# A fused tokenizer, mixer and mixture-of-experts block: row-tiled float32, weights spread by DMA, one order list

### Which function is being tuned?

```python
def reference(x, txt, ...):
    h = tokens(x)                       # 2x2 conv, stride 2; softmax attention over the 144 tokens of an image
    h = concatenate([h, txt], axis=1)   # 16 images x 272 tokens x 64, float32
    h = h + mixer(layernorm(h))
    h = h + experts(layernorm(h))
    return h

def mixer(x):
    pos = cumsum(value_p * cos_p) * cos_p + cumsum(value_p * sin_p) * sin_p   # value_p = x @ Wvp + bvp
    key, query = tanh(tanh(x @ Wk1 + bk1) @ Wk2 + bk2) * pi, (same with Wq)
    content = sum over k of (cumsum(cos(key_k) * v) * cos(query_k) + cumsum(sin(key_k) * v) * sin(query_k))
    g = softmax(relu(x @ Wg1 + bg1) @ Wg2 + bg2)
    c = g[0] * pos / sqrt(position) + g[1] * content / sqrt(32 * position)
    return x + (norm(c) * ln_g + ln_b) @ Wo + bo

def experts(x):                          # 8 experts, hidden size 256
    w_dense = softmax of the two largest of x @ Wg + bg, zero elsewhere
    for e in range(8):
        out += w_dense[:, e] * (gelu(x @ W1[e] + b1[e]) @ W2[e] + b2[e])
```

### Which lines change?

- Every product is plain float32. A product over 64 features is a matmul on rows 0 to 63 for one image half and one on rows 64 to 127 for the other, issued in turn, each into its own PSUM bank (hidden, phases, scores, memory, first expert product), or one over 128 rows with a block-diagonal weight (values, content, the two gates). The splits into high and low parts are gone, and so are the zero-padded keys.
- Norms: the mean is subtracted and the scale multiplied by two operations for a whole group, instead of one operation for each block of 64.
- Routing weights of a group go to HBM and come back, spread over the partitions, by eight DMAs; the second bias is added in the same VectorE operation that multiplies the weight in.
- The sine and cosine streams are one operation over both; content's bias and copy are one VectorE operation.
- One written list gives the order. It has no `keep_warm` stages, and experts of groups 0 and 1 stand among the mixers of the late pairs.

```diff
+ORDER = """
+qkv:0 exps:0 scores:0 qkv:1 exps:1 scores:1 probs_n:0 qkv:2 probs_t:0 probs_n:1 qkv:3 mix:0 probs_t:1 exps:2
+scores:2 scores:3 qkv:4 exps:3 probs_n:2 mix:1 tok_out:0 probs_n:3 qkv:5 probs_t:2 tok_out:1 probs_t:3 exps:4
+scores:4 scores:5 mix:2 qkv:6 h0_t:0 mix:3 tok_out:2 exps:5 probs_n:4 ln1_stats:0 probs_t:4 tok_out:3 probs_n:5
...
+ln3_norm:0 streams:5 recall:3 gate_t:2 xn2_t:0 memory:4 route:0 gate_z:3 trig:5 expert:0 memory:5 gate_p:1
+route_t:0 mix_gate:3 expert:1 recall:4 phase_abs:6 phases:7 content:6 phase_abs:7 weights_t:0 values:6 streams:6
+gate_t:3 recall:5 combine:1 ln2_stats:1 expert:2 gate_p:2 expert_out:0 expert_out:1 expert:3 ln2_norm:1
+combine:2 streams:7 values:7 content:7 expert_out:2 trig:6 norm_s:1 memory:6 attn_out:1 ln3_stats:1 gate_z:4
+trig:7 mix_gate:4 expert:4 expert_out:3 ln2_stats:2 expert:5 expert_out:4 expert:6 gate_p:3 expert_out:5
+expert_out:6 ln3_norm:1 ln2_norm:2 expert:7 memory:7 gate_t:4 xn2_t:1 recall:6 route:1 expert_out:7 norm_s:2
+route_t:1 expert:8 attn_out:2 recall:7 weights_t:1 ln3_stats:2 expert:9 ln3_norm:2 expert_out:8 gate_p:4
...
+expert:29 expert_out:27 expert_out:28 expert:30 expert_out:29 expert:31 expert_out:30 expert:32 weights_t:4
+expert_out:31 expert:33 expert_out:32 expert:34 expert_out:33 expert:35 expert_out:34 expert:36 expert_out:35
+expert:37 expert_out:36 expert:38 expert_out:37 expert:39 expert_out:38 expert_out:39 finish:3 finish:4
+"""
+PLAN = [(name, int(i)) for name, i in (item.split(":") for item in ORDER.split())]
...
+            def spread_weights(g):
+
+                n = 128 * GW[g]
+                sp.wait_ge(S["wt_sb"], g + 1)
+                sp.dma_start(rows_of[g], wt[:, g % 2, 0:n]).then_inc(S["rows_out"], 16)
+                if g >= 2:
+                    sp.wait_ge(S["scaled_sb"], E * (g - 1))
+                sp.wait_ge(S["rows_out"], 16 * (g + 1))
+                for q in range(E // 2):
+                    for h in range(2):
+                        src = rows_of[g][8 * h + 2 * q:8 * h + 2 * q + 2, :].unsqueeze(0).to_broadcast([64, 2, n])
+                        sp.dma_start(wide[64 * h:64 * h + 64, g % 2, 2 * q:2 * q + 2, 0:n], src)\
+                            .then_inc(wide_ld[q], 16)
+
+            spread_weights(0)
...
@@ moments, normalise, split_tokens (VectorE)
-                dve.tensor_scalar(vare[:, g % 2, 0:n], mvar[:, 0:n], 1.0 / 64, EPS, ALU.mult, ALU.add)\
+                dve.tensor_scalar(vare[:, kind, g % 2, 0:n], mvar[:, 0:n], 1.0 / 64, EPS, ALU.mult, ALU.add)\
                     .then_inc(var_ok[kind], 1)
-
-            def normalise(kind, g, src, dst):
+                n = 64 * nb(g)
+                dve.tensor_tensor(blocks(dst[:, 0:n]), blocks(src[:, 0:n]), spread(mean[:, kind, g % 2, 0:nb(g)], nb(g)),
+                                  ALU.subtract).then_inc(centred[kind], 1)
+
+            def normalise(kind, g, dst):
+                n = nb(g)
                 dve.wait_ge(rstd_ok[kind], g + 1)
-                for k in range(nb(g)):
-                    ins = dve.tensor_scalar(dst[:, 64 * k:64 * k + 64], src[:, 64 * k:64 * k + 64],
-                                            mean[:, g % 2, k:k + 1], rstd[:, g % 2, k:k + 1],
-                                            ALU.subtract, ALU.mult)
-                return ins
-
-            def split_tokens(kind, g):
-
-                n = nb(g)
-                x = blocks(xn[:, g % 2, 0:64 * n])
-                high = dve.tensor_copy(hl[:, g % 2, 0:n, 0, :].bitcast(F32R), x)
-                if kind == 0:
-                    high.then_inc(S["high0"], 1)
-                    return
-                link(high)
-                dve.tensor_tensor(hl[:, g % 2, 0:n, 1, :], x, hl[:, g % 2, 0:n, 0, :], ALU.subtract)\
-                    .then_inc(hl_ok[kind], 1)
+                dve.wait_ge(centred[kind], g + 1)
+                return dve.tensor_tensor(blocks(dst[:, 0:64 * n]), blocks(dst[:, 0:64 * n]),
+                                         spread(rstd[:, kind, g % 2, 0:n], n), ALU.mult)
...
@@ keys of the tokenizer (VectorE)
-                    for h in range(2):
-                        r = slice(64 * h, 64 * h + 64)
-                        ins = dve.tensor_scalar(ks[r, h, i, :], ps[r, 0, SI:2 * SI],
-                                                col("bk", 0, 64 * h, 64 * h + 64), None, ALU.add)
-                    ins.then_inc(S["qk_sb"], 1)
+                    dve.tensor_scalar(ks[:, i, :], ps[:, 0, SI:2 * SI], col("bk"), None, ALU.add)\
+                        .then_inc(S["qk_sb"], 1)
...
@@ streams (VectorE)
-                    for k, t in enumerate((cos_p, sin_p)):
-                        ins = dve.scalar_tensor_tensor(out=y[:, i % 2, k, :], in0=ps[:, 0, 0:L], scalar=col("vp"),
-                                                       in1=t[:, :], op0=ALU.add, op1=ALU.mult)
-                    ins.then_inc(S["vp_used"], 1)
+                    dve.scalar_tensor_tensor(out=y[:, i % 2, :, :], in0=over(ps[:, VAL_BANK[i], 0:L], 2),
+                                             scalar=col("vp"), in1=turn_p[:, :, :], op0=ALU.add, op1=ALU.mult)\
+                        .then_inc(S["vp_used"], 1)
                     dve.wait_ge(S["vp_used"], i + 1)
-                    for k in range(2):
-                        ins = dve.tensor_tensor_scan(cum[:, i % 2, k, :], ones[:, :], y[:, i % 2, k, :], 0.0,
-                                                     ALU.mult, ALU.add)
-                    ins.then_inc(S["cum_sb"], 1)
+                    dve.tensor_tensor_scan(cum[:, i % 2, :, :].rearrange("p k t -> p (k t)"), ones[:, :],
+                                           y[:, i % 2, :, :].rearrange("p k t -> p (k t)"), 0.0,
+                                           ALU.mult, ALU.add).then_inc(S["cum_sb"], 1)
...
@@ expert_out (VectorE)
-                    dve.tensor_tensor(scaled[:, i % 2, 0:64 * n], ps[:, 4 + i % 2, 0:64 * n],
-                                      wide[:, i % 2, 0:64 * n], ALU.mult).then_inc(S["scaled_sb"], 1)
+                    dve.wait_ge(wide_ld[e // 2], 32 * (g + 1))
+                    if i == 0:
+                        dve.wait_ge(S["b2_sb"], 1)
+                        dve.wait_ge(S["mix_mm"], NP)
+                    if e == 0:
+                        if g >= 2:
+                            dve.wait_ge(S["fin_mm"], g - 1)
+                        total = acc[:, g % 2, 0:n]
+                    else:
+                        if i >= 3:
+                            dve.wait_ge(S["acc_sb"], added(g, max(e - 2, 0)))
+                        total = scaled[:, i % 2, 0:n]
+                    dve.scalar_tensor_tensor(out=total, in0=ps[:, OUT_BANK[i % 2], 0:n], scalar=b2_col[:, e:e + 1],
+                                             in1=wide[:, g % 2, e, 0:n], op0=ALU.add, op1=ALU.mult)\
+                        .then_inc(S["scaled_sb"], 1)
...
@@ TensorE
-            def exact(outp, lhs_parts, rhs_parts, start=True, stop=True):
-
-                pe.matmul(outp, lhs_parts[0], rhs_parts[0], start=start, stop=False)
-                return pe.matmul(outp, lhs_parts[1], rhs_parts[1], start=False, stop=stop)
...
-                            for h in range(2):
-                                k = 2 * w + h
-                                q = 2 * (w - ws[0]) + h
-                                ins = pe.transpose(ps[:, 7 - s, 128 * q:128 * q + 128],
-                                                   hl[:, i % 2, k, :, :].rearrange("p a d -> p (a d)"), ident[:, :])
+                            q = w - ws[0]
+                            ins = pe.transpose(ps[:, 7 - s, 128 * q:128 * q + 128],
+                                               src[:, i % 2, 128 * w:128 * w + 128], ident[:, :])
...
-                    wk1 = (split(spl_h, "kq1"), split(spl_l, "kq1"))
+                    pe.wait_ge(S["xt_sb"], XT_DONE[LAST_GROUP[i]])
+                    if i == 0:
+                        pe.wait_ge(ld["spl"], 16)
+                    take(2, "hid_sb", i + 1)
+                    take(3, "hid_sb", i + 1)
                     for h in range(2):
-                        x = xhl[:, h, L * i:L * i + L]
-                        ins = exact(ps[:, 2 + h, 0:L], wk1, (x, x))
+                        r = slice(64 * h, 64 * h + 64)
+                        ins = pe.matmul(ps[:, 2 + h, 0:L], kq1[r, :], xt[r, L * i:L * i + L],
+                                        start=True, stop=True)
...
+                    pe.matmul(ps[:, VAL_BANK[i], 0:L], vp_w[:, :], xt[:, L * i:L * i + L], start=True, stop=True)\
+                        .then_inc(S["vp_mm"], 1)
...
-                    for h in range(2):
-                        for k, (m, size) in enumerate(MCH):
-                            ins = pe.matmul(ps[0:size, 2 + 2 * (i % 2) + h, MOFF[k]:MOFF[k] + L - m],
-                                            keyz[:, i % 2, h, m:m + size], trig[:, 1, L * i + m:L * i + L],
+                    take(MEM_BANK[i], "mem_sb", i + 1)
```

(88 more changed lines are left out.)

429 lines of the change are left out of this document (165 added, 264 removed).

### What does the profiler show before the change?

One profiled execution on the slowest core, in us unless ns is written; L12 is line 12 of the kernel. 1 busy time (PEld: TensorE's weight loads), 2 busy tenths in 40 slices (PEclk: granted clock), 3 DMA queues, 4 the chain that ended last, 5 costly groups with the idle time before them and its releaser, 6 DMA issues.

```text
span 356.2 us, 5084 instructions
## 1 busy us (share of the span) xinstructions
PE 319.3 (90%) x1682; PEld 209.4 (59%) x1682; DVE 228.6 (64%) x685; ACT 181.7 (51%) x347; POOL 129.3 (36%) x123
## 2 busy tenths in 40 slices
PE   8548978498779799999889999999999999999994
PEld 6438865465567586776655656455564555454552
DVE  4897895759934757965746685647847575646211
ACT  4524765155432744431455566555646665557562
POOL 2750014517752755431024224422424133422322
PEclk9876985588986969999999999999999999999998
DMA  8500000000000000000000001000010001000100
GB/s 259 208 1 2 1 2 0 0 2 1 2 0 0 4 0 0 3 0 2 0 0 3 0 0 24 0 3 0 1 29 2 0 0 30 2 2 0 30 0 17
DMA packets 7401, 5.59 MB, mean 16 GB/s; under 512 B 4880, under 2 KB 6576, under 8 KB 7248
## 3 DMA queue, kind: packets, MB, share of 16 engines
q1 hardware_dynamic: 6800, 4.81, 4.4%
q10 hardware_dynamic: 576, 0.47, 0.5%
HBM read 4.16 MB, written 1.11 MB: 15 GB/s over the span
## 4 chain that ended last, share of the span: by engine, by line
PE 75%; DVE 18%; ACT 3%; issue 2%; DMA 1%; POOLq 0%; POOL 0%; DVEq 0%; ACTq 0%
PE ps L1119 18%; PE ps L836 14%; PE ps L837 11%; PE ps L1005 5%; PE ps L1107 4%; PE ps L1019 4%; DVE arena L573 2%; DVE xn L622 2%; PE ps L932 2%; PE ps L884 2%; PE ps L991 2%; PE ps L894 2%; PE ps L906 1%; PE ps L860 1%; DVE stat L607 1%
## 5 line engine op out<-in xcount | busy, mean ns | idle before, releaser
L400 POOL TENSOR_TENSOR w_raw<-w_raw,vs 128x512 f32<-128x512 f32 (+2 forms) x40 | 44.8, 1120 | 105.1 <-DVE vs L824 105.1
L533 ACT ACTIVATE arena<-ps,cols 128x1024 f32<-128x1024 f32 (+2 forms) x80 | 74.5, 982 | 16.6 <-PE ps L837 16.4
L1119 PE MATMUL ps<-arena,w 128*64 128x512 f32 (+2 forms) x320 | 67.2, 541 | 0.6 <-ACT w_raw L541 0.6
L836 PE MATMUL ps<-xhl,w_h 128*128 128x512 f32 (+1 forms) x144 | 59.2, 411 | 0.0
L824 DVE TENSOR_TENSOR vs<-ps,w_raw 128x512 f32<-128x512 f32 (+2 forms) x40 | 24.4, 611 | 52.3 <-PE ps L1119 52.0
L837 PE MATMUL ps<-xhl,w_l 128*128 128x512 f32 (+1 forms) x144 | 55.0, 382 | 0.0
L352 POOL TENSOR_TENSOR rstd<-vare,minus_half 128x8 f32<-128x8 f32 (+2 forms) x15 | 22.2, 1484 | 71.4 <-DVE vare L616 71.4
L541 ACT ACTIVATE w_raw<-ps 128x512 f32<-128x512 f32 (+2 forms) x40 | 21.3, 532 | 40.0 <-PE ps L1107 40.0
L1119 PEld LDWEIGHTS ps<-arena,w 128*64 128x64 f32 x320 | 19.5, 136 | 29.5 <-issue 25.6
L836 PEld LDWEIGHTS ps<-xhl,w_h 128*128 128x128 f32 x144 | 27.0, 188 | 11.6 <-issue 7.3
L837 PEld LDWEIGHTS ps<-xhl,w_l 128*128 128x128 f32 x144 | 27.1, 189 | 3.5
(11 more groups left out here) (165 smaller groups left out, 604.8 us busy)
## 6 DMA issues: line engine op xcount, KB each, us to landing
w_raw<-in_w SPq DMA_DIRECT2D x1, 1024.0 KB, 7.8
out<-res SPq DMA_DIRECT2D x6, 128.0 KB, 2.1
h0s<-in_txt SPq DMA_DIRECT2D x1, 512.0 KB, 6.5
w<-in_w SPq DMA_DIRECT2D x1, 512.0 KB, 8.9
arena<-in_x_a SPq DMA_DIRECT2D x1, 288.0 KB, 4.2
arena<-in_x_b SPq DMA_DIRECT2D x1, 288.0 KB, 4.9
phase<-in_phase ACTq DMA_DIRECT2D x1, 272.0 KB, 4.0
tokw<-in_tokw SPq DMA_DIRECT2D x1, 256.0 KB, 4.4
```

Source lines behind the costliest of these rows:

```text
L400: pool.tensor_tensor(acc[:, g % 2, 0:128 * GW[g]], acc[:, g % 2, 0:128 * GW[g]], scaled[:, i % 2, 0:128 * GW[g]], ALU.add).then_inc(S["acc ...
L533: act.activation(hidden_e[:, k % 4, 0:2 * n].rearrange("p (h t) -> p h t", h=2), halves, ACT.Gelu, bias=col("b1", 2 * (i % E) + j))\
L836: pe.matmul(outp, lhs_parts[0], rhs_parts[0], start=start, stop=False)
L1119: ins = pe.matmul(ps[64 * h:64 * h + 64, 4 + i % 2, 0:n], w2[:, 2 * (i % E) + j, :], hidden_e[:, (2 * i + j) % 4, n * h:n * h + n], start= ...
```

### How fast was the old version?

| | |
|---|---|
| median of 3 runs | 357.82 us (355.64 to 359.15) |
| profiled execution | 356.2 us span, 5084 instructions |
| TensorE busy | 319.3 us (90%), 1682 matmuls |
| VectorE busy | 228.6 us (64%) |
| ScalarE busy | 181.7 us (51%) |
| GpSimd busy | 129.3 us (36%) |
| chain that ended last | TensorE 75%, VectorE 18%, ScalarE 3% |

### Did it help?

Faster: a run takes 25.8% less time than it did.

The kernel takes 264.06 us (263.79 to 265.64, 4 runs) where it took 358.26 us (355.64 to 359.15, 4 runs): a ratio of 0.742, 95% interval 0.736 to 0.747, or 94 us less. The profiled execution after spans 262.2 us.

What follows compares the result with a forecast made beforehand. TensorE bounds the kernel before; after, VectorE paces the first half, TensorE the experts behind the last mixer. 145 + 118 + 6 us of tail = 269 us, taken as 266 for some overlap; 8 in 10 between 240 and 292.

Steps and rivals of the forecast that it cites:

- the savings named beside the sum: TensorE: 47 us on the first expert product, 18.3 on weight spreading, 55 on mixer products, scores and transposes, 13 on warming matmuls.
- VectorE alone paces the first stretch: Up to the last mixer: VectorE takes over with 128 us of work, nine tenths filled, so 145 us.
- The second stretch is TensorE's: Behind the last mixer: 31 experts at 3.35 us, 104 us, plus 14 of norm transposes and routing, 6 of tail.
- Row halves run side by side: Row-half float32 matmuls assumed to overlap like the second expert product's column halves, 67.2 us for 320 of 541 ns.
- the saving on the first product: First expert product on TensorE: from 114 us to about 67 like the second, 47 us saved.
- TensorE falls to 186 us: Whole kernel: TensorE's time falls from 319 to about 186 us, not itself the gain.
- the savings of the mixers: TensorE: one float32 form for mixer products, scores and transposes, instead of split or zero-padded ones, saves an estimated 55 us.
- the routing weights spread by DMA: Expert weights: the spreading by matmul, 18.3 us of TensorE, goes.
- the round trip through HBM hides: Routing weights: their DMA round trip should hide, since the DMA engines are nearly idle.
- The rival: Row halves don't overlap; TensorE back above 270 us, kernel near 358 us; no separate chance, within 1% 0.01, slower 0.03.
- its largest term: In the rival, the first expert product takes 134 us, where the main forecast has about 67.
- the 20 us forecast for the mixers: In the rival, without overlap of row halves, the mixers take 20 us more.

### Why the time was predicted rightly, and which steps were wrong

The time was forecast as 266 us and measured as 264.06. The sum held in part because it was made of what each stretch would cost afterwards, not of what the change would save. It held in part by luck: the first stretch was priced by VectorE alone, while TensorE turned out as full there, and two of the savings named beside the sum were wrong.

In what follows the first stretch ends, and the second begins, with the last recall matmul, the last one that TensorE does for a pair of images in the mixer: at 140.5 us after the change, at 172.3 us before.

**Main cause.** The gain of 94 us has two parts of like size. With the new operations under the old order the kernel took 311.94 us, so 46.5 us come from the operations and 47.9 from the order. Within the order's part, the experts of the first groups standing among the mixers are the core: with only their 9 first and 8 second products moved behind the last mixer the kernel took 296.9 us, 32.8 more, and the mixers were not done any sooner (last recall at 141.2 us against 140.5). The new order puts 26.6 us of TensorE work into time that TensorE otherwise spent waiting or at a lower clock. The other 15 us of the order's part were not taken apart. Of the operations, three were put back one at a time in the new kernel: the spreading of the routing weights by matmul cost 23.3 us, the norms by blocks 12.3, the first expert product as fp32r pairs 8.4. The two parts depend on each other, as behind the last recall the old order leaves 15.7 us of the routing weights' DMAs in the chain, and the new one none.

**Partly wrong: VectorE alone paces the first stretch.** Forecast: TensorE falls, VectorE has 128 us of work ahead of the last mixer and is nine tenths filled, so 145 us. Measured: 122.5 us of work in 140.5 us, 87%. Up to 94.5 us, where the first expert product starts, VectorE does lead, with some 54 us of the chain that ended last against TensorE's 17. From there to the last recall TensorE leads, with 32 us against 8, and is busy 44.7 of 46.0 us. Three runs bear on it. With 26.6 us of TensorE work taken out, the stretch stayed as long, at a granted clock of 0.63 in place of 1.00 from 94.5 us on. With the norms by blocks, 5.8 us more of VectorE, it grew by 11.6 us. With the first product over full rows, 11.2 us more of TensorE and no more of VectorE, it grew by 10.3 us. So the new order fills both engines, VectorE for 122.5 and TensorE for 123.1 of 140.5 us, and in these runs more work on either lengthened the stretch. The forecast had TensorE at 186 us in all and at 118 behind the last mixer, which leaves it 68 us here; that the fuller TensorE did not break the sum is luck.

**The second stretch is TensorE's.** Forecast: 31 experts at 3.35 us, 14 us of transposes and routing and 6 us of tail, together 124 us. Measured: 121.7 us, with 55.0 + 53.3 us of expert products, some 8.8 us of other matmuls and 4.6 us in which TensorE is idle.

**Row halves run side by side.** Forecast from the column halves of the second product, which take 67.2 us for 320 instructions of 541 ns. The conclusion was right and that ground thin: over full rows, where nothing runs side by side, 320 instructions of 538 ns take 126.4 us, also less than their sum of 172 us. Measured in halves: 70.0 us for the first product; over full rows the kernel takes 316.5 us. The Trainium skill, "TensorEngine Tiling (Array Packing)", section "Overview", gives up to 2 times for a dimension of 64 or less; the runs show 3.53 / 1.92 = 1.84 times in the chain.

**Wrong: the saving on the first product.** The forecast added up the busy times of the old product's two groups of fp32r matmuls, those with the high and those with the low part of the weight, 59.2 + 55.0 = 114 us, and took 47 us as saved. But these matmuls alternate and overlap in the pipeline, so that the same microseconds count in both groups. In the chain they step every 0.23 us, 2.05 us for an expert of 512 columns against 1.92 us now. With fp32r pairs put back, all in one group, they are busy 74.2 us against 70.0, and the kernel took 272.4 us, 8.4 more; only 1.7 us of these lie in the second stretch, where 31 of the 40 products run. As a form of arithmetic the new product is hardly faster than the old one. The Trainium skill, "FP8 and Floating Point Precision", section "TensorE Precision Notes", counts four passes for true float32; the trace agrees, with two instructions of 0.44 us each over full rows at 512 columns, where an fp32r matmul steps in 0.23. Two halves at once with four passes each are as much as four fp32r matmuls in turn.

**Wrong: TensorE falls to 186 us.** It fell from 319.3 to 240.2. Of the 54 us that it fell short, some 43 are the first product: 47 us taken as saved, 4.2 measured. The rest lies in the savings of the mixers, which were estimated and not measured apart. The Trainium skill, "Perfetto Trace Analysis", section "Identifying the Most-Contended Engine", says that the busy share of matmuls is not a good measure of how close a kernel is to the roofline, because matmuls are pipelined. The pipelining shows here as well: the groups of TensorE before add up to 405 us, more than its 319.3 us.

**Too small: the routing weights spread by DMA.** Forecast: the 18.3 us of the matmul that spread them go. With the matmul put back the kernel took 287.3 us, 23.3 more. The second stretch grew by 17.7 us, for 13.3 us of these matmuls and 5.1 us in which TensorE sits idle ahead of them and of the second product; the first grew by 5.9 us, which was not taken apart. That the round trip through HBM hides was right for TensorE in the new order: its idle time ahead of the second product is 0.0 us, while VectorE waits 10.2 us for these DMAs. It doesn't hide in every order: under the old one four of these DMAs, 15.7 us, are in the chain.

**The rival.** Row halves don't overlap, and the kernel ends near 358 us. The run with full rows in the first product alone took 316.5 us, 42 us under the kernel before. The other row-tiled products stayed as they were, so the whole rival was not tried; but its largest term was, at 52.5 us where 67 were forecast. With the 20 us forecast for the mixers added it would be near 337 us, an estimate, so 358 was too high a figure.

### What carries over to other kernels?

Price a changed stretch by its cost afterwards, from steps along the chain that ended last; never add the busy times of two groups of matmuls that alternate. Ask for each stretch which engine paces it, and how much room the others have: work placed there is free until that room is used up. Here 26.6 us of expert products were, and in the same stretch 11.2 us more on TensorE cost 10.3 us. A float32 product over 64 features in row halves costs about what a pair of fp32r matmuls over 128 rows does, so its worth lies in what need not be prepared for it.

### What was not expected of the hardware?

- Work that fills an engine can speed up the work beside it: with 26.6 us of products taken out of the mixers' stretch TensorE ran at a granted clock of 0.63 there (0.50 from 120 to 140 us), against 1.00 with them, and was busy 31.2 us with mixer matmuls that had taken 18.1 us.
- A large GpSimd operation went along with a slow VectorE operation: while GpSimd rounded 128 x 2048 values to fp32r in 5.99 us, a VectorE operation on 128 x 144 values took 3.35 us, against 0.36 us otherwise.
- Eight fp32r matmuls of 512 columns stand in the records with a mean of some 400 ns each and pass in 2.05 us; eight row-tiled float32 instructions with a mean of 554 ns over all sizes pass in 1.92 us.
